# Attention over a 32x32 image: a finer order of the first loads, projections respread over the first units, wider warm-up matmuls

**Trace summary.** The page is one execution under the profiler, slowest core; times in us unless marked ns, Lnnn a source line. Parts: engine busy times, 40 slices in busy tenths (PEclk is TensorE's granted clock), DMA queues, the critical chain, the costliest instruction groups (busy, mean ns, idle before and its releaser), DMA issues.

```text
span 506.9 us, 7693 instructions; the slowest of 8 cores (503.6 to 506.9 us)
## 1 busy us (share of the span) xinstructions
PE 495.7 (98%) x2334; PEld 403.2 (80%) x2334; DVE 433.3 (85%) x581; ACT 373.5 (74%) x702; POOL 370.8 (73%) x294
## 2 busy tenths in 40 slices
PE   7998999999999999999999999999999999999996
PEld 5786768888888777888888888889888888777785
DVE  2568998989899999999889978889988998999865
ACT  4536977788788889877878667777777878888830
POOL 4537886879767998888677776777666886799851
PEclk9999999999999999999999999999999999999999
DMA  8458362636472474606155461625225261742225
GB/s 223 149 135 200 116 187 36 147 114 147 145 167 55 125 157 118 129 15 129 51 125 158 126 150 37 147 74 125 64 63 99 80 142 39 155 114 63 60 57 167
DMA packets 49559, 58.19 MB, mean 115 GB/s; under 512 B 29007, under 2 KB 31311, under 8 KB 49262
## 3 DMA queue, kind: packets, MB, share of 16 engines
q1 hardware_dynamic: 49518, 57.70, 46.1%
HBM read 23.01 MB, written 9.56 MB: 64 GB/s over the span
## 4 chain that ended last, share of the span: by engine, by line
PE 90%; POOL 3%; DVE 2%; issue 2%; ACT 1%; DMA 1%; SPq 0%; DVEq 0%; ACTq 0%
PE ps_g L530 19%; PE ps_o L584 11%; PE s L564 11%; PE ps_o L586 11%; PE st_all L669 10%; PE st_all L671 10%; PE ps_g L547 7%; PE st_all L530 2%; POOL p_hl L1173 2%; PE st_all L570 2%; PE st_all L571 1%; PE ps_o L530 1%; DVE acc L964 1%; PE s L530 1%; PE ps_o L547 1%
## 5 line engine op out<-in xcount | busy, mean ns | idle before, releaser
L1173 POOL TENSOR_TENSOR p_hl<-p,p_hl 128x512 fp32r<-128x512 f32 x256 | 326.1, 1296 | 105.4 <-ACT p_hl L872 105.4
L869 ACT ACTIVATE p<-st_all 128x512 f32<-128x512 f32 x256 | 154.2, 602 | 80.8 <-PE st_all L671 68.3
L967 DVE TENSOR_REDUCE nm<-s 128x1 fp32r<-128x1024 f32 x126 | 153.5, 1218 | 27.7 <-PE s L564 27.4
L964 DVE TENSOR_TENSOR acc<-acc,p 128x512 f32<-128x512 f32 x224 | 155.1, 692 | 8.8 <-ACT p_hl L872 1.9
L872 ACT ACTIVATE p_hl<-st_all 128x512 fp32r<-128x512 f32 x256 | 154.9, 605 | 0.0
L584 PE MATMUL ps_o<-p_hl,v_hl 128*128 128x512 f32 x256 | 100.7, 393 | 0.4 <-POOL p_hl L1173 0.4
L669 PE MATMUL st_all<-q,k 128*128 128x512 f32 x256 | 100.0, 390 | 0.7 <-issue 0.7
L586 PE MATMUL ps_o<-p_hl,v_hl 128*128 128x512 f32 x256 | 100.1, 391 | 0.0
L671 PE MATMUL st_all<-q,k 128*128 128x512 f32 x256 | 100.0, 390 | 0.0
L564 PE MATMUL s<-k,q 128*128 128x512 f32 x248 | 77.8, 395 | 1.1 <-DVE nm L967 0.8
L584 PEld LDWEIGHTS ps_o<-p_hl,v_hl 128*128 128x128 f32 x256 | 48.1, 188 | 16.2 <-issue 3.8
(11 more groups left out here) (168 smaller groups left out, 657.8 us busy)
## 6 DMA issues: line engine op xcount, KB each, us to landing
k<-qk_h SPq DMA_DIRECT2D x32, 256.0 KB, 4.2
wq_pair<-wq_d SPq DMA_DIRECT2D x10, 512.0 KB, 5.3
ring_all<-x_in SPq DMA_DIRECT2D x16, 256.0 KB, 4.4
q<-qk_h SPq DMA_DIRECT2D x16, 256.0 KB, 3.8
q<-qk_l SPq DMA_DIRECT2D x16, 256.0 KB, 4.9
k<-qk_l SPq DMA_DIRECT2D x16, 256.0 KB, 5.1
q<-q SPq DMA_DIRECT2D x31, 128.0 KB, 5.1
rinv<-rinv_d SPq DMA_DIRECT2D x31, 128.0 KB, 3.0
```

Of the source, the lines that this page charges most:

```text
L869: nc.scalar.activation(p[:, to, :], st[slot % RING][:], ACT.Exp, scale=SCALE)
L964: nc.vector.tensor_tensor(acc[:], acc[:], probs, ALU.add).then_inc(acc_done, 1)
L967: nc.vector.tensor_reduce(nm[:, it:it + 1], bank, AXX, ALU.max, negate=True).then_inc(max_done, 1)
L1173: nc.gpsimd.tensor_tensor(p_l[:, to, :], p[:, to, :], p_h[:, to, :].bitcast(f32), ALU.subtract).then_inc(pl_done, 1)
```

**Starting point.**

| what | value |
|---|---|
| timed runs, median of 3 | 526.8 us (525.61 to 574.39) |
| profiled execution, its own time | 508.89 us |
| its span, slowest core | 506.9 us (all cores 503.6 to 506.9) |
| TensorE (PE) busy | 495.7 us, 98% |
| VectorE (DVE) busy | 433.3 us, 85% |
| ScalarE (ACT) busy | 373.5 us, 74% |
| GpSimd (POOL) busy | 370.8 us, 73% |
| chain that ended last | PE 90%, POOL 3%, DVE 2%, issue 2%, ACT 1%, DMA 1% |

**Task.**

```python
def _L0_conv_ref(x, w_qkv, b_qkv, w_proj, b_proj):
    B, C, H, W = x.shape                 # 16, 512, 32, 32
    S = H * W                            # 1024 positions
    d_k = C // N_HEADS                   # 8 heads of 64
    xr = x.reshape(B, C, S).transpose(0, 2, 1)
    qkv = (xr @ w_qkv + b_qkv).reshape(B, S, N_HEADS, 3 * d_k)
    q, k, v = jnp.split(qkv, 3, axis=-1)
    attn = softmax(einsum('bihd,bjhd->bijh', q, k) * d_k ** -0.5, axis=2)
    out = einsum('bijh,bjhd->bihd', attn, v).reshape(B, S, C)
    out = out @ w_proj + b_proj
    return out.transpose(0, 2, 1).reshape(B, C, H, W) + x
```

**Patch.** The first loads come in smaller pieces and in another order: one chunk of `x`, the weights of the first quarter of the contraction, another chunk of `x`, and so on; the splits on ScalarE and VectorE and the waits of TensorE follow. The 18 warm-up matmuls read 256 columns of `acc_h` in place of 128 columns of `ones`. ScalarE splits the second pair's value weights ahead of head 0's queries and keys. VectorE takes two row maxima earlier and one low part of the values later; TensorE does half of the last value projection behind a score. The projections of heads 2 and 3 start at units 1, 4, 7 and 11 in place of 2, 4, 10 and 12, and splits of late weights go to later units.

```diff
+    for unit in (2, 10, 12):
+        del FIRST_GROUPS[unit]
+    FIRST_GROUPS |= {1: ("qk", 4, 3), 7: ("qk", 6, 4), 11: ("qk", 7, 3)}
...
-    W_LATE = {5: 2, 9: 3}
+    W_LATE = {10: 3, 12: 2}
...
-    W_LAST = {4: slice(0, HALF_K), 6: slice(HALF_K, KT)}
+    W_LAST = {12: slice(0, HALF_K), 20: slice(HALF_K, KT)}
...
+        K_PARTS = [slice(0, 1), slice(1, HALF_K), slice(HALF_K, KT)]
+        K_OF = [range(ks.start, ks.stop) for ks in K_PARTS]
...
-            for ks, loaded in zip(K_HALVES, (w_begun, w_loaded[0])):
-                load_w(0, ks, loaded)
-                for k in range(ks.start, ks.stop):
-                    load_x_first(k)
+            load_x_first(0)
+            load_w(0, K_PARTS[0], w_begun[0])
+            load_x_first(KT)
+            load_w(0, K_PARTS[1], w_begun[1])
+            load_x_first(1)
+            load_x_first(1 + KT)
+            load_w(0, K_PARTS[2], w_loaded[0])
+            for k in K_OF[2]:
+                load_x_first(k)
+                load_x_first(k + KT)
...
-            pe.wait_ge(ones_set, 1)
+            pe.wait_ge(ones_set, 2)
             for _ in range(WARM_UP):
-                nc.tensor.matmul(ps_g[:, 0:P], ones[:], ones[:], start=True, stop=True)
+                nc.tensor.matmul(ps_g[:, 0:2 * P], ones[:], acc_h[:, 0:2 * P], start=True, stop=True)
...
             pe.wait_ge(vl_done, 2)
-            first_v(3)
+            project_v(v_banks[3], 0, 3, wv, range(NT))
             pe.wait_ge(max_done, EARLY + 1)
             first_scores(0, EARLY + 1, s1).then_inc(s1_done, 1)
+            project_v(v_banks[3], 0, 3, wv, range(NT, 2 * NT)).then_inc(v_done, 1)
...
             w_high_v(0)
+            act.wait_ge(w_loaded[1], 16)
+            w_high_v(1)
             act.wait_ge(bqk_loaded, 16)
             for n in range(NH):
                 act.wait_ge(qk_done, n + 1)
                 qk_high(0, n, qk_banks[n])
-            act.wait_ge(w_loaded[1], 16)
-            w_high_v(1)
...
             nc.vector.memset(ones[:].bitcast(f32), 1.0).then_inc(ones_set, 1)
+            nc.vector.memset(acc_h[:, 0:2 * P].bitcast(f32), 1.0).then_inc(ones_set, 1)
...
             v_low(1, v_banks[1])
+            dve.wait_ge(s1_done, EARLY + 1)
+            maximum(EARLY, s1[:])
             for n in range(NH):
                 dve.wait_ge(h_done, n + 3)
                 qk_low(1, n, qk_banks[n + 2])
+            dve.wait_ge(s1_done, EARLY + 2)
+            maximum(EARLY + 1, s1[:])
             dve.wait_ge(vh_done, 3)
             v_low(2, v_banks[2])
-            dve.wait_ge(s1_done, EARLY + 1)
-            maximum(EARLY, s1[:])
-            dve.wait_ge(s1_done, EARLY + 2)
-            maximum(EARLY + 1, s1[:])
-            dve.wait_ge(vh_done, 4)
-            v_low(3, v_banks[3])
-            dve.wait_ge(vl_done, V0)
...
+                    if U == 0 and B.first:
+                        dve.wait_ge(vh_done, V0)
+                        v_low(3, v_banks[3])
+                        dve.wait_ge(vl_done, V0)
```

More of the change, by code:

```diff
@@ L229, in attention_kernel @@
         w_loaded = [sem(f"w_loaded{j}") for j in range(PAIRS)]
-        w_begun = sem("w_begun")
+        w_begun = [sem(f"w_begun{i}") for i in range(2)]
         wp_loaded = [sem(f"wp_loaded{k}") for k in range(KT)]
@@ L244, in attention_kernel @@
         q_copied = sem("q_copied")
+        zeroed = sem("zeroed")
         ready = sem("ready")
@@ L299, in attention_kernel @@
         ALL_K = slice(0, KT)
-        K_HALVES = [slice(i * HALF_K, (i + 1) * HALF_K) for i in range(2)]
+        K_PARTS = [slice(0, 1), slice(1, HALF_K), slice(HALF_K, KT)]
+        K_OF = [range(ks.start, ks.stop) for ks in K_PARTS]
         def v_place(i):
@@ L357, in load_w, with load_x_first @@
                              ).then_inc(loaded, 16)
-            def load_x_first(k):
-                for c in (k, k + KT):
-                    sp.dma_start(x_stage[c], x_chunk(0, c)).then_inc(x_staged[c], 16)
+            def load_x_first(c):
+                sp.dma_start(x_stage[c], x_chunk(0, c)).then_inc(x_staged[c], 16)
             def store_wqk(j):
-                sp.wait_ge(wqk_low[j], 2 if j in (0, 3) else 1)
+                sp.wait_ge(wqk_low[j], {0: 3, 3: 2}.get(j, 1))
                 sp.dma_start(wq_d[2 * j:2 * j + 2].rearrange("h p s k c -> p h (s k c)"),
@@ L607, in _ @@
                         if i:
-                            pe.wait_ge(wqk_low[0], k // HALF_K + 1)
+                            pe.wait_ge(wqk_low[0], min(k, HALF_K) + 1)
                         elif j and k == KT - 1 and n == 1:
@@ L613, in _ @@
                         else:
-                            pe.wait_ge(wqk_high[0], k // HALF_K + 1)
+                            pe.wait_ge(wqk_high[0], min(k, HALF_K) + 1)
                             pe.wait_ge(x_high, NH * k + n + 1)
@@ L618, in _ @@
                         mm.then_inc(qk_done, 1)
-                for n in range(NH):
+                    if k == 0:
+                        project_qk(qk_banks[2 + n], 0, 1, n, range(NT // KT))
+                for n in range(NH) if k > 0 else ():
                     mm = project_qk(qk_banks[2 + n], 0, 1, n, range(k * NT // KT, (k + 1) * NT // KT))
@@ L821, in w_high_v @@
                 nc.scalar.activation(high, raw, ACT.Copy).then_inc(wv_high[j], 1)
-            for ks, loaded in zip(K_HALVES, (w_begun, w_loaded[0])):
+            act.wait_ge(x_staged[0], 16)
+            split_x(0, 0, x_stage[0])
+            act.wait_ge(w_begun[0], 16)
+            w_high_qk(0, K_PARTS[0])
+            act.wait_ge(x_staged[KT], 16)
+            split_x(0, KT, x_stage[KT])
+            for i, loaded in ((1, w_begun[1]), (2, w_loaded[0])):
                 act.wait_ge(loaded, 16)
-                w_high_qk(0, ks)
-                for k in range(ks.start, ks.stop):
+                w_high_qk(0, K_PARTS[i])
+                for k in K_OF[i]:
                     for c in (k, k + KT):
@@ L851, in _ @@
                 v_high(i, v_banks[i])
-            act.wait_ge(wqk_low[0], 2)
+            act.wait_ge(wqk_low[0], 3)
             act.wait_ge(wv_low[0], 1)
@@ L993, in _, with w_low_first, x_low_begun @@
             nc.vector.memset(ones[:].bitcast(f32), 1.0).then_inc(ones_set, 1)
-            for i, ks in enumerate(K_HALVES):
-                high, low, raw = qk_part(0, ks)
+            nc.vector.memset(acc_h[:, 0:2 * P].bitcast(f32), 1.0).then_inc(ones_set, 1)
+            def w_low_first(i):
+                high, low, raw = qk_part(0, K_PARTS[i])
                 dve.wait_ge(wqk_high[0], i + 1)
                 nc.vector.tensor_tensor(low, raw, high.bitcast(f32), ALU.subtract).then_inc(wqk_low[0], 1)
[L998 to L1001, removed]
+            def x_low_begun(k):
+                dve.wait_ge(x_high, 2 * k + 1)
+                nc.vector.tensor_tensor(xs[1][:, k, cols(0)], x_stage[k], xs[0][:, k, cols(0)].bitcast(f32),
+                                        ALU.subtract).then_inc(x_low_first[0], 1)
+            x_low_begun(0)
+            w_low_first(0)
+            for i in (1, 2):
+                w_low_first(i)
+                for k in K_OF[i]:
+                    x_low_begun(k)
             k = KT - 1
@@ L1147, in _ @@
             for i in range(2):
-                nc.gpsimd.memset(k2[i][0:D, :].bitcast(f32), 0.0)
+                nc.gpsimd.memset(k2[i][0:D, :].bitcast(f32), 0.0).then_inc(zeroed, 1)
             for k in range(KT - 1):
@@ L1156, in _ @@
                 nc.gpsimd.tensor_tensor(low, raw, high.bitcast(f32), ALU.subtract).then_inc(wv_low[j], 1)
+            pool.wait_ge(zeroed, 2)
             for i in range(2):
@@ L1176, in body @@
                     if U in W_LAST and B.first:
-                        w_low_qk(3, W_LAST[U], U // 2 - 1)
+                        w_low_qk(3, W_LAST[U], U // 8)
                     if U % 16 in (3, 7) and B.on(pair := (U - 19) // 16, KT):
```

**After the run.** Slower: a run takes 1.3% more time than it did.

The changed kernel took 516.5 us in the median of 4 runs (516.17 to 525.09); the ratio to the kernel before is 1.0131, 95% interval 1.0114 to 1.0148. So it is 1.3% slower, where 0.6% faster was forecast. (The timed runs of before named ahead were disturbed; an undisturbed one beside them took 509.89 us, and ratios here are of undisturbed runs only.)

What follows compares the result with a forecast made beforehand. TensorE, busy 98% of the span, was taken as the bound. Terms 1.0 + 1.5 + 0.7 + 0.8 = 4.0 us, less 0.6 us for new waits, gave about 3.4 us (0.6%): 523.4 us, range 505 to 528.

Steps and rivals of the forecast that it cites:

- TensorE bounds the kernel, and only the first 80 us can change: Whole kernel: TensorE busy 98% of the span; only its waits and slow matmuls of the first 80 us can be won.
- The first projection 1 us earlier: Kernel start: with x loaded first and a quarter of the weights behind it, the first projection starts about 1 us earlier.
- 1.5 us from full pace in the first projections, by wider warm-up matmuls: First projections until about 13.5 us: some 13 matmuls save 0.2 us each, 2.6 us, of which 1.5 us counted.
- 0.7 us by splitting the value weights earlier: Start: TensorE's 0.7 us wait for the value weights' low part should go, as ScalarE splits them earlier.
- The gain of the start carries through: Sum: the start's 1.0, 1.5 and 0.7 us count towards the kernel's time, with 0.6 us off the total for new waits.
- 0.8 us from spreading the projections and moving the weight splits later: Units, 40 to 50 and 60 to 80 us: TensorE idles 0.9 and 0.6 us; these moves may return 0.8 us.
- The stated danger: Second pair's weights land late, ScalarE holds head 0's queries and keys, late splits crowd GpSimd: 3 us lost, 530 us.
- The range of 505 to 528 us: Whole kernel: range around the predicted 523.4 us, its low end covering runs at the profile's pace; slower had chance 0.04.

**Why the prediction was wrong.**

**The main cause.** The change lets ScalarE split the second pair's value weights ahead of head 0's queries and keys, so GpSimd's low parts, its rows of ones and its weight splits run at the same time as two small copies on VectorE that TensorE waits for. Before, GpSimd began that chain at 21.78 us, after the copies, of 0.42 us each. In the changed kernel the copies took 1.84 and 5.75 us on the slowest core, and TensorE stood idle for 6.94 us. Its granted clock fell to 0.50 in that time and stayed there until 33.7 us, and the first value projection took 5.23 us in place of 3.12 us. With GpSimd made to wait for the copies, and nothing else altered, the ratio fell from 1.0131 to 1.0025; with the copies replaced by the same tiles made from PSUM, GpSimd untouched, to 1.0034. Two different ways of taking the collision away give back three quarters to four fifths of the loss. No run put ScalarE's order alone back; that its early split sets off GpSimd's chain is read from the rows, where GpSimd's first instruction waits for that split.

The rows of the slowest cores sum up. A unit is an eighth of a head's work, 64 to an image, and starts here with ScalarE's first exponential of it. From before (core 6) to after (core 3), unit 0 starts at 45.3 us instead of 37.4 us (+7.9), units 0 to 8 take 26.4 instead of 25.5 us (+0.9), 8 to 14 20.5 instead of 21.8 us (-1.3), 14 to 18 +0.1, 18 to 20 8.4 instead of 7.4 us (+1.0), and the rest 401.5 instead of 402.3 us (-0.8): together +7.8 us, as the spans differ.

**It strikes a core by chance, and the slowest core counts.** On the five cores where the second pair's weights landed early and GpSimd's split of them started at 16.9 to 18.0 us, the copies took 0.4 to 1.1 us each. On the three others it started at 18.3 us or later, and on each of them 0.61 us ahead of the first copy; two had the long wait, and the third had 0.94 and 1.14 us. In each of the executions of 516.2 to 516.8 us one to three cores lie between 511.9 and 514.7 us. That this was the same stall in the two of them without a trace is not shown: with the collision gone, single cores still reached 511.6 us (GpSimd made to wait) and 513.5 us (the same, with warm-up matmuls of 128 columns).

**What held the copies up.** The Trainium skill's page *SBUF — State Buffer*, section "Who interferes with whom", has VectorE in a two-port mode and GpSimd share a pair of ports as a lock: whichever issues first holds it for its whole instruction and the other blocks. The Trainium skill's page *VectorE: DVE Perf Modes*, section "Why PSUM operands drop a tier", says that the two-port mode needs both SBUF ports, so a PSUM operand excludes it. The traces fit both, though they do not name the mode: 0.42 us from SBUF with GpSimd idle, 0.74 to 0.76 us from PSUM, and the tiles made from PSUM were never held up. On one point the measurement goes further: the second copy did not get in after the instruction that held it up, but only after GpSimd's last, 5.75 us after its own start; there the measurement decides.

**Step by step.**

- *TensorE bounds the kernel, and only the first 80 us can change.* Nearly right: from the start of unit 20 to that of unit 127 the mean is 378.5 us before and after. The stretch that changed reaches to unit 20, 104.6 us before (core 6) and 113.1 us after (core 3), not to 80 us.
- *The first projection 1 us earlier.* Right in size: 7.8 us in the mean of the cores before, 6.5 us after.
- *1.5 us from full pace in the first projections, by wider warm-up matmuls.* Mis-sized. Taking the warm-up back to 128 columns moved the last of those 48 matmuls by 0.3 us and the time not measurably (ratio 1.0032 against 1.0025). The warm-up takes as long with 256 columns as with 128 (4.21 and 4.10 us), and brings full pace early on some cores only, and the last chunk of x is split no sooner: from 13.5 to 15.2 us before, from 14.2 to 14.9 us after (all cores). Earlier start and pace together put the start of the last of the 48 matmuls at 19.6 us in the mean instead of 21.0 us, 1.4 us won where these two terms had 2.5 us.
- *0.7 us by splitting the value weights earlier.* The step that failed. The wait for the low part went, but that same move of ScalarE's instruction made GpSimd's chain collide with the copies. The forecast took the copies at their old length; they were in no term of the sum. They measured 1.84 and 5.75 us on the slowest core instead of 0.42 us each, and even on the six cores without the long wait TensorE waited 0.2 to 2.3 us for the second copy, where before it had waited 0.7 us for the low part.
- *The gain of the start carries through.* It doesn't: with the collision removed, and the projections of heads 2 and 3 and the late splits back at their old units, unit 0 starts 1 to 2 us sooner, and units 0 to 8 take 1.6 us more, 1.1 to 1.2 us of it TensorE's wait for head 1's keys near 42 us, whose moves did not become earlier. The ratio is 0.9997.
- *0.8 us from spreading the projections and moving the weight splits later.* A gain came, and more than forecast: units 8 to 14 take 20.5 instead of 21.8 us, though no run tells the respread projections from the moved splits there. But the moved splits also worked against it. The split moved to unit 12 held SyncE, which waits for it at unit 11 to store the weights (6.6 us on core 5); head 3's keys then came late and TensorE waited at unit 18. With the collision gone and that store moved to unit 21, units 18 to 20 fell from 10.1 to 7.6 us in the mean and the kernel was 0.2% faster than before.
- *The stated danger*, late weights holding ScalarE, was half seen: ScalarE did wait for them, 2.59 us on the slowest core, but started head 0's queries at 19.23 us, not later than before (19.88 us). Three microseconds were feared for the wrong engine.
- *The range of 505 to 528 us.* That 516.5 us lies inside it is no merit: it was laid around timed runs of 526.8 us and drawn down to the profile's 508.9 us, so that a loss of 1.3% fell inside it like a gain.

**What to carry to other kernels.**

When a change starts one engine's work earlier, list what will run beside it, not only what it released: a copy from SBUF to SBUF on VectorE that took 0.42 us with GpSimd quiet took up to 5.75 us beside it, and TensorE behind it stood idle for 6.94 us. A split or store moved "later, out of the way" must be checked against the in-order queue that waits for it. Where the slowest of several cores counts, look at all cores: a chance collision on one is the time of all.

**What was not expected of the hardware.**

- A 64x512 float32 copy on VectorE, 0.42 us alone, took 5.75 us beside back-to-back GpSimd instructions and ended 0.29 us behind the last of them.
- An idle time of TensorE of 2 to 3 us can cost twice, and need not. With GpSimd waiting for the copies, core 7 waited 2.58 us for head 3's keys, its granted clock was then 0.66 from 100 to 105 us, and units 18 to 20 took 11.7 us; core 1 waited 2.50 us, its clock stayed at 1.00, and they took 10.0 us. On core 5, with a wait of 3.32 us and a clock of 0.71, they took 12.3 us, on core 0, with a wait of 0.80 us, 8.4 us.
- 18 warm-up matmuls of 256 columns take 4.21 us, of 128 columns 4.10 us.
